# Query features in one buffer per half, and experts' weights split straight into SBUF

## The chip, the core and the metric

The kernel runs on one core of a Trainium2 chip. The metric is the device time of one execution in microseconds (us); lower is better. Three executions of the kernel before took 1364.26, 1370.57 and 2954.26 us, so the median is 1370.57 us. One more execution, the one whose profile is read here, took 1361.14 us.

## The reference

The input `x` is 8 batches of 1024 tokens of 256 features. A layer norm gives `xn`; two branches read it, and their sum is added to `x`.

```python
# attention: 16 heads of 16; 64 random features per head
Q, K, V = heads(xn @ Wq + bq), heads(xn @ Wk + bk), heads(xn @ Wv + bv)
feat = lambda t: relu(einsum('bhsd,hfd->bhsf', t / norm(t), projection)) + 0.1
Qp, Kp = feat(Q), feat(K)
KV = einsum('bhsf,bhsd->bhfd', Kp, V);  K_sum = Kp.sum(axis=2)
attn = (einsum('bhsf,bhfd->bhsd', Qp, KV) / einsum('bhsf,bhf->bhs', Qp, K_sum)) @ Wo + bo
# mixture of experts: 8 experts 256 -> 1024 -> 256, each token goes to 2
probs = softmax(xf @ router_w.T);  k_probs, k_idx = top_k(probs, 2)
# a token's place in its expert is its rank among the tokens before it; beyond 2561 it is dropped
h = silu(buf[e] @ w1[e]);  y = h @ w2[e]
out = x + attn + (xn + sum over the two experts of k_probs * y)
```

## The kernel before

**Numbers.** Each float32 operand of a matmul is held as two float16 parts, high and low, and three passes (high times high, high times low, low times high) are summed in PSUM. So every operand has to be split: ScalarE writes the high part and VectorE the difference.

**Stage one, attention.** One turn for each batch `b` (`pe_turn`, `act_turn`, `dve_turn`, `pool_turn`, `sp_turn`, one for each engine). The first part of a turn finishes attention of batch `b`, the second prepares batch `b + 1`: projections, norms, the sum over keys. Query features (16 heads as 8 pairs, for each half of 512 tokens) are made by TensorE in four banks (L849), taken by ScalarE (`q_relu`, L558) and VectorE (`q_low`, L1380) into `rq`, and read again by TensorE in `attend` (L863), one of eight tiles of 128 tokens at a time; VectorE adds each product to a constant part (`constant_part`, L1389; `attend_drain`, L1396). `rq` holds one half, so attends of the first half have to be over before features of the second are written. The small results of TensorE go through a ring of three banks, whose order is the list `BODY`.

After the last attend VectorE works out where each token goes in its expert (`place`, L1341 to L1359). GpSimd then scatters 16 records for a batch (`scatter`, L1100), refines the norms of the next batch's second half (`norm_refine`, L1088 to L1093), and only then can VectorE divide those values by the norms (`v_over_norm`, L1309).

**Experts' weights.** Each expert is four pieces of 128 x 1024 float32, 512 KB each. In turn `b` the four pieces of expert `b` are loaded into two buffers (`w_load`, L409), split by ScalarE (`w_high`, L531) and VectorE (`w_low`, L1274) into two further buffers, and stored to DRAM (`w_store`, L414). At the end of stage one eight loads of 2 MB each bring them back (L517) into `we`, an area that attention's buffers had until then.

**Stage two, experts.** Tiles `t` of 256 rows (64 of them), then of 128 (7). GpSimd loads the tile's row numbers (`meta_load`, L1169), gathers the rows (`gather`, L1177), and adds the results to the output (`add_out`, L1184). SyncE turns the gathered rows with DMA transposes (`rows_turn`, L465). TensorE computes `hidden(t)` (L991) and after it `expert_out(t - 1)` (L1007). ScalarE does `silu(t)` (L669) and then `y_scale(t - 1)` (L679); VectorE splits the hidden values (`hidden_split`, L1553 and L1555). All of it is static per engine, in program order. GpSimd's order matters below; its loop reads

```python
for u in range(LASTG if last else GRP):
    t = g * GRP + u
    if not (last and u >= LASTG - 3):
        gather(t + 3, u + 3)
    if not (first and u == 0):
        hold(pool, added, 16 * done(t))
    if not (last and u >= LASTG - 4):
        meta_load(t + 4, u + 4)
    ...
    add_out(t, u)
```

and `add_out(t)` begins with `hold(pool, my_read, done(t + 1))`, a wait for `y_scale(t)`. `hold` is an ordinary wait on a semaphore.

## Time and profile before

| what | value |
|---|---|
| median of the three executions | 1370.57 us |
| the profiled execution | 1361.14 us |
| its span | 1359.5 us |
| seven turns of attention (0 to 6) and their prologue | 0 to 556.5 us |
| last turn and passage to the experts | 556.5 to 618.0 us |
| experts' stage | 618.0 to 1359.5 us |
| busy over the span: TensorE, VectorE, GpSimd, ScalarE | 86%, 61%, 51%, 46% |

The shares are means over two stages with different limits. In the stage of the experts TensorE is busy nearly all the time, and the chain of work that ended last goes through its lines L991 and L1007 for half of the span. In a turn of attention VectorE is the busiest engine, and the chain changes between VectorE, TensorE and GpSimd. The span begins with the first instruction and ends with the last, and 1.64 us of the execution's time lie outside it. "Idle before" beside an instruction is how long its engine had done nothing, and the name after the arrow is what it waited for; "issue" means nothing that the profile shows.

### The profile page before, as it was taken

Reading aid. Unit: us, or ns where it says so; the run is one execution under the profiler, and the core shown is the slowest. Engines: PE = TensorE matmul, PEld = TensorE weight load, DVE = VectorE, ACT = ScalarE, POOL = GpSimd, SP = SyncE. Lnnn points to the kernel's source line nnn. Section 1 sums busy time; section 2 is a strip of 40 time slices with the busy share of each in tenths; the row PEclk is TensorE's granted clock in tenths of the full one; section 3 lists DMA queues with packets and bytes.
Section 4 is the critical chain, followed back from the end, with each engine's and each line's share of the span. In section 5 each row is a group of like instructions: output and inputs, shape, how many; then the busy total and the mean of one; then the engine's idle time right before and its main releaser. Section 6 shows DMA issues by size and latency. Waiting matters only on the chain.

```text
span 1359.5 us, 37786 instructions
## 1 busy us (share of the span) xinstructions
PE 1166.7 (86%) x14168; PEld 942.9 (69%) x14168; DVE 826.6 (61%) x1953; ACT 618.8 (46%) x1101; POOL 697.4 (51%) x646
## 2 busy tenths in 40 slices
PE   4678787878787878547999999999999999999986
PEld 2546464545464545236878888888888888888875
DVE  6789999989999997743344444444444444444432
ACT  3567676777676767322222332233323332333221
POOL 3328282818181818351465555555555555555442
PEclk9779898989898989578999999999999999999999
DMA  4106060516151505059754444455544444444440
GB/s 146 53 33 188 33 188 33 186 35 187 34 184 37 156 33 185 36 171 297 219 89 78 75 76 79 75 79 75 76 75 79 73 79 75 76 78 77 67 55 10
DMA packets 150984, 131.84 MB, mean 97 GB/s; under 512 B 88897, under 2 KB 139330, under 8 KB 149794
## 3 DMA queue, kind: packets, MB, share of 16 engines
q1 hardware_dynamic: 118530, 94.66, 24.6%
q0 software_dynamic: 32288, 34.78, 16.1%
q8 instruction: 127, 2.08, 0.7%
q14 instruction: 39, 0.32, 0.1%
HBM read 60.90 MB, written 51.69 MB: 83 GB/s over the span
## 4 chain that ended last, share of the span: by engine, by line
PE 62%; DVE 16%; POOL 10%; issue 7%; ACT 2%; DMA 2%; SPq 0%; DVEq 0%; ACTq 0%; POOLq 0%
PE bank L1007 26%; PE bank L991 26%; POOL slot_table L1100 7%; DVE area L1380 4%; PE bank L863 3%; PE bank L849 2%; PE bank L832 1%; PE bank L804 1%; DMA area<-experts_split 1%; DVE area L1371 1%; POOL area L1088 1%; PE bank L743 1%; DVE area L1405 1%; PE bank L889 1%; DVE area L1282 1%
## 5 line engine op out<-in xcount | busy, mean ns | idle before, releaser
L991 PE MATMUL bank<-area 128*128 128x256 f16 (+1 forms) x3408 | 377.8, 269 | 22.3 <-DMA area<-xg 16.9
L1553 DVE TENSOR_SCALAR area<-area 128x512 f16<-128x512 f32 (+1 forms) x284 | 125.0, 440 | 419.5 <-ACT area L669 411.4
L991 PEld LDWEIGHTS bank<-area 128*128 x3408 | 325.0, 98 | 65.8 <-issue 24.8
L1007 PE MATMUL bank<-area 128*128 x3240 | 365.6, 273 | 5.0 <-DVE area L1555 5.0
L1007 PEld LDWEIGHTS bank<-area 128*128 128x128 f16 x3240 | 316.0, 98 | 43.3 <-issue 6.6
L1184 POOL DMA_INDIRECT out_dram<-area,mt x135 | 219.1, 1623 | 226.1 <-ACT area L679 194.7
L1100 POOL DMA_INDIRECT slot_table<-area x128 | 148.1, 1157 | 213.2 <-DVE dump_f L1359 173.0
L669 ACT ACTIVATE area<-bank 128x512 f32<-128x512 f32 (+1 forms) x284 | 163.6, 576 | 189.7 <-PE bank L991 188.0
L679 ACT ACTIVATE area<-bank,mt 128x256 f32<-128x256 f32 x135 | 56.9, 470 | 319.7 <-PE bank L1007 319.7
L1555 DVE SCALAR_TENSOR_TENSOR area<-area 128x512 f16<-128x512 f32 (+1 forms) x284 | 189.5, 667 | 9.8
L1177 POOL DMA_INDIRECT xg<-xn_split,mt x135 | 136.0, 1007 | 43.1 <-issue 40.5
L1169 POOL DMA_DIRECT2D mt<-slot_table x71 | 52.8, 743 | 90.0 <-issue 90.0
L558 ACT ACTIVATE area<-bank 128x512 f16<-128x512 f32 x128 | 66.9, 601 | 70.1 <-PE bank L863 47.4
L743 PE MATMUL bank<-area,w_hl 128*128 128x512 f16 x384 | 89.8, 392 | 1.3 <-ACT area L576 1.3
L1380 DVE SCALAR_TENSOR_TENSOR area<-bank,area 128x512 f16<-128x512 f32 x128 | 79.5, 683 | 8.8 <-ACT area L558 7.5
L863 PEld LDWEIGHTS bank<-area 128*128 128x128 f16 x1536 | 44.8, 105 | 47.0 <-issue 28.6
L863 PE MATMUL bank<-area 128*128 128x34 f16 x1536 | 47.0, 190 | 34.1 <-issue 18.4
L743 PEld LDWEIGHTS bank<-area,w_hl 128*128 128x128 f16 x384 | 37.6, 100 | 46.5 <-issue 7.6
L1061 POOL TENSOR_TENSOR area<-area 128x1024 f16<-128x1024 f32 x16 | 34.9, 2182 | 52.9 <-ACT area L570 52.9
L849 PE MATMUL bank<-area,p_hl 32*128 32x512 f16 x384 | 42.3, 445 | 15.1 <-DVE area L1380 14.9
L768 PE MATMUL bank<-w_hl,area 128*128 128x264 f16 x384 | 50.0, 277 | 5.9 <-ACT area L605 5.9
L768 PEld LDWEIGHTS bank<-w_hl,area 128*128 128x128 f16 x384 | 35.5, 98 | 27.9 <-ACT area L605 7.9
(190 smaller groups left out, 1362.8 us busy)
## 6 DMA issues: line engine op xcount, KB each, us to landing
area<-in_w_dram SPq DMA_DIRECT2D x32, 512.0 KB, 5.5
experts_split<-area SPq DMA_DIRECT2D x32, 512.0 KB, 5.1
area<-experts_split SPq DMA_DIRECT2D x8, 2048.0 KB
area<-in_x_dram SPq DMA_DIRECT2D x16, 512.0 KB, 7.1
xn_split<-area SPq DMA_DIRECT2D x16, 512.0 KB, 2.9
out_dram<-area SPq DMA_DIRECT2D x32, 256.0 KB
xg<-xn_split,mt POOLq DMA_INDIRECT x135, 2.9
area<-xg SPq DMA_TRANSPOSE x135
```

The costliest lines, as they stand in the source:

```text
L669: nc.scalar.activation(h32[j].rearrange("p a b -> p (a b)")[:, 0:n], big[j][:, 0:n], ACT.Silu, scale=1.0 / R_SCALE).then_inc(mh_silu, 1)
L743: mm = nc.tensor.matmul(big[n][:, :], w_hl[:, wl, k, c0:c0 + P], xT[half][:, xl * KC + k, :], start=(i == 0 and k == 0), stop=(i == 2 and ...
L768: mm = nc.tensor.matmul(dst[:, 0:D + E], xT[half][:, xl * KC + k, tl * P:(tl + 1) * P], w_hl[:, wl, k, 2 * D:], start=(i == 0 and k == 0), ...
L863: mm = nc.tensor.matmul(dst[:, p_ * KVW:(p_ + 1) * KVW], rq[:, p_, rl, tl * P:(tl + 1) * P], kv_hl[:, kl, p_, :], start=(i == 0), stop=(i ...
L991: mm = nc.tensor.matmul(big[j][:, i2 * n:(i2 + 1) * n], we[:, bass.ds(e * EXPERT + (k * 2048 + wl * 1024 + c * P), P)], moe_xT[t % XT][:, ...
L1007: mm = nc.tensor.matmul(yb[:, a * D:(a + 1) * D], hT[u % 2][:, c, hl, a * P:(a + 1) * P], we[:, bass.ds(e * EXPERT + off, D)], start=(c == ...
L1100: nc.gpsimd.indirect_dma_start(meta, bass.IndirectOffsetOnAxis(slot_i[:, k, t:t + 1], 0), rec[:, k, t, :], None).then_inc(meta_stored, 16)
L1177: nc.gpsimd.indirect_dma_start(xg[:, t % XR, a, :], None, xs, bass.IndirectOffsetOnAxis(mt[:, u % GRP, a, 0:1], 0)).then_inc(rows_in[t % X ...
L1184: nc.gpsimd.indirect_dma_start(orows, bass.IndirectOffsetOnAxis(mt[:, u % GRP, a, 0:1], 0), y_sb[u % 2][:, a, :], None, bounds_check=last_ ...
L1380: v.scalar_tensor_tensor(rq[:, p_, 1, :], big[n % BIG_BANKS][:, :], 0.0, rq[:, p_, 0, :], ALU.max, ALU.subtract).then_inc(qf_split, 1)
L1553: v.tensor_scalar(hi, h, H_SCALE, None, ALU.mult).then_inc(mh_step, 1)
L1555: v.scalar_tensor_tensor(lo, h, H_SCALE, hi, ALU.mult, ALU.subtract).then_inc(mh_split, 1)
```

## The change

1. `rq` becomes two buffers, one per half, 16 KB per partition more. The 16 pairs of features of both halves are now made in a row in four groups, and the eight attends follow. `BODY` changes to match. The buffers of the attention's output (`o_hl`, `oT`) lie in the first `rq`.
2. The copies of the split weights in DRAM are gone, with their stores, their loads and their two staging buffers. `w_high` and `w_low` write straight into `we`. The raw pieces get two buffers of their own.
3. As `we` is shared with attention's buffers except for expert 0's part, only expert 0 is split in stage one, one piece in each of the turns 0 to 3. The other 28 pieces are split in stage two, one per tile: piece `f = t + 4` (counting four pieces to an expert) in tile `t`. Their loads are issued by SyncE: pieces 4 and 5 in turns 2 and 3, and piece `t + 2` behind the transposes of tile `t`, from tile 4 on.
4. In the last turn `place` and the table of tiles come after all query features.

**ScalarE, from the start of the experts' stage.** L669 or L631 is `silu`, L679 or L641 `y_scale`, and L497 `w_high`. Before:

```order
L669 ACTIVATE area<-bank 128x512 [waits mh_split,mh_filled] x4
L679 ACTIVATE area<-bank,mt 128x256 [waits my_filled]
L679 ACTIVATE area<-bank,mt 128x256
L669 ACTIVATE area<-bank 128x512 [waits mh_split,mh_filled] x4
L679 ACTIVATE area<-bank,mt 128x256 [waits my_filled]
```

and now:

```order
L631 ACTIVATE area<-bank 128x512 [waits mh_split,mh_filled] x4
L497 ACTIVATE area<-w_raw 128x1024 [waits w_in1]
L641 ACTIVATE area<-bank,mt 128x256 [waits my_filled]
L641 ACTIVATE area<-bank,mt 128x256
L631 ACTIVATE area<-bank 128x512 [waits mh_split,mh_filled] x4
L497 ACTIVATE area<-w_raw 128x1024 [waits w_in0]
L641 ACTIVATE area<-bank,mt 128x256 [waits my_filled]
```

The copy of a weight piece, with a wait for its load, stands between `silu` of a tile and `y_scale` of the tile before.

**SyncE, tiles 4 to 6 of the experts' stage.** L449 is `rows_turn` and L406 `w_load`; before, only the transposes stood here.

```order
L449 DMA_TRANSPOSE area<-xg 128x4x128 [waits mh_filled,rows_in0]
L449 DMA_TRANSPOSE area<-xg 128x4x128
L406 DMA w_raw<-in_w_dram 128x4x256 [waits w_lo]
L449 DMA_TRANSPOSE area<-xg 128x4x128 [waits mh_filled,rows_in1]
L449 DMA_TRANSPOSE area<-xg 128x4x128
L406 DMA w_raw<-in_w_dram 128x4x256 [waits w_lo]
L449 DMA_TRANSPOSE area<-xg 128x4x128 [waits mh_filled,rows_in2]
```

Each load of a piece stands behind the two transposes of a tile, which wait for the gather of that tile.

**VectorE, the query part of a turn.** L1380 or L1341 is `q_low`, L1389 or L1350 `constant_part`, L1396 or L1357 `attend_drain`. Before:

```order
L1389 TENSOR_TENSOR area<-area 128x272 [waits attn_taken]
L1389 TENSOR_TENSOR area<-area 128x272 x3
L1396 TENSOR_TENSOR area<-bank,area 128x272 [waits attn_filled,dve_attn]
L1380 SCALAR_TENSOR_TENSOR area<-bank,area 128x512 [waits feat_relu] x8
L1396 TENSOR_TENSOR area<-bank,area 128x272 [waits attn_filled] x4
```

and now:

```order
L1341 SCALAR_TENSOR_TENSOR area<-bank,area 128x512 [waits feat_relu] x3
L1350 TENSOR_TENSOR area<-area 128x272 [waits attn_taken]
L1350 TENSOR_TENSOR area<-area 128x272 x3
L1357 TENSOR_TENSOR area<-bank,area 128x272 [waits attn_filled,dve_attn]
L1357 TENSOR_TENSOR area<-bank,area 128x272 [waits attn_filled] x7
```

The same instructions stand there; the eight drains have moved behind the last features.

The diff, cut to what the prediction speaks of:

```diff
--- before.py
+++ after.py
@@ -80,8 +80,8 @@
     return [("attn", n) for n in names]
 
 
-BODY = (attn("vsum", "kvT") + prep("xT0", "xT1") + attn("rank", "cn", "ab0", "ab1", "ab2", "ab3")
-        + prep("xT2", "xT3") + attn("ab4", "ab5", "ab6", "ab7") + prep("v0", "v1", "nrm0", "v2", "v3", "nrmT0") + attn("oT0", "oT1")
+BODY = (attn("vsum", "kvT") + prep("xT0", "xT1") + attn("rank", "cn") + prep("xT2", "xT3")
+        + attn("ab0", "ab1", "ab2", "ab3", "ab4", "ab5", "ab6", "ab7") + prep("v0", "v1", "nrm0", "v2", "v3", "nrmT0") + attn("oT0", "oT1")
         + attn("out0", "out1", "oT2", "oT3") + prep("nrm1", "v4", "v5", "nrmT1") + attn("out2", "out3")
         + prep("v6", "v7"))
 PREP = [u for u in BODY if u[0] == "prep"]
...
@@ -198,9 +197,10 @@
         tab_col = sb("tab_col", [P, 2], F32)
         xg = sb("xg", [P, XR, 2, 2 * D], F16)
 
-        AREA = 16384 + 166528 + 3072
+        AREA = 177792
         EXPERT = 4 * 2 * 1024
         area = sb("area", [P, AREA // 4], F32)
+        w_raw = [sb(f"w_raw{i}", [P, 1024], F32) for i in range(2)]
         cursor = [EXPERT // 2]
 
         def view(shape, dt):
@@ -232,7 +232,7 @@
         rk_near = view([2, KC, 512], F32)
         rk_far = xg.rearrange("p a b c -> p (a b c)").bitcast(F32).rearrange("p (t m n) -> p t m n", t=2, m=KC)
         rk = [rk_near, rk_far]
-        rq = view([PAIRS, 2, HS], F16)
+        rq = [view([PAIRS, 2, HS], F16) for _ in range(2)]
         kvt = view([256], F32)
         cs_b = view([H, HD + 1], F32)
         kvf = view([PAIRS, KVW], F32)
...
@@ -394,24 +391,19 @@
 
         w1_rows = w1.rearrange("e k f -> (e k) f")
         w2_rows = w2.rearrange("e f d -> (e f) d")
-        ws_rows = wsplit.rearrange("e p c h n -> (e p) c (h n)")
+        we_parts = we.rearrange("p (e c h n) -> p e c h n", e=E, c=4, h=2)
 
         def w_load(sp, e, c):
 
             if c < 2:
                 src = w1_rows[bass.ds(e * D + c * P, P), :]
-                dst = w_raw[c % 2]
+                dst = w_raw[c % 2][:, :]
             else:
                 src = w2_rows[bass.ds(e * FF + (c - 2) * 4 * P, 4 * P), :].rearrange("(c p) d -> p c d", p=P)
                 dst = w_raw[c % 2].rearrange("p (c d) -> p c d", c=4)
-            if c >= 2:
+            if e > 0 or c >= 2:
                 hold(sp, w_lo, e * 4 + c - 1)
             sp.dma_start(dst, src).then_inc(w_in[c % 2], 16)
-
-        def w_store(sp, e, c):
-            dst = ws_rows[bass.ds(e * P, P), c, :]
-            hold(sp, w_lo, e * 4 + c + 1)
-            sp.dma_start(dst, w_st[c % 2].rearrange("p h n -> p (h n)")).then_inc(w_out[c % 2], 16)
 
         def x_load(sp, b, half):
 
@@ -441,20 +433,12 @@
             if body:
                 xs_store(sp, b + 1, 0)
                 xs_store(sp, b + 1, 1)
-            w_store(sp, b, 0)
-            w_load(sp, b, 2)
-            w_store(sp, b, 1)
-            w_load(sp, b, 3)
             out_store(sp, b, 0)
             out_store(sp, b, 1)
-            w_store(sp, b, 2)
-            if body:
-                w_load(sp, b + 1, 0)
-            w_store(sp, b, 3)
-            if body:
-                w_load(sp, b + 1, 1)
             out_store(sp, b, 2)
             out_store(sp, b, 3)
+            if b < 4:
+                w_load(sp, (b + 2) // 4, (b + 2) % 4)
 
         def rows_turn(sp, t):
 
@@ -500,35 +484,17 @@
             sp_turn(sp, B - 2, "body", x_next=False)
 
 
-            for n in range(2):
-                sp.wait_ge(w_out[n], 16 * 2 * (E - 1))
-            for e in range(E):
-                if e == 1:
-                    sp_turn(sp, B - 1, "tail")
-                    for n in range(2):
-                        sp.wait_ge(w_out[n], 16 * 2 * E)
-                    wait_read(sp, "attn", "out3", B - 1)
-                    for n in range(2):
-                        sp.wait_ge(out_stored[n], 16 * 2 * B)
-                    sp.wait_ge(meta_stored, 16 * TOPK * NT * B)
-                    wait_read(sp, "attn", "tab", B - 1)
-                if e > 0:
-                    sp.wait_ge(experts_in, 16 * e)
-                sp.dma_start(we[:, e * EXPERT:(e + 1) * EXPERT],
-                             wsplit[e].rearrange("p c h n -> p (c h n)")).then_inc(experts_in, 16)
-                if e > 0:
-                    rows_turn(sp, e - 1)
-            sp.wait_ge(experts_in, 16 * E)
-            for t in range(E - 1, MT):
+            sp_turn(sp, B - 1, "tail")
+            for t in range(MT):
                 rows_turn(sp, t)
-
-
-        def w_high(act, e, c, first=False):
+                if 4 <= t < 4 * (E - 1) + 2:
+                    w_load(sp, (t - 2) // 4 + 1, (t - 2) % 4)
+
+
+        def w_high(act, e, c):
 
             hold(act, w_in[c % 2], (e * 2 + c // 2 + 1) * 16)
-            if not (first and c < 2):
-                hold(act, w_out[c % 2], (e * 2 + c // 2) * 16)
-            nc.scalar.activation(w_st[c % 2][:, 0, :], w_raw[c % 2], ACT.Copy, scale=R_SCALE).then_inc(w_hi, 1)
+            nc.scalar.activation(we_parts[:, e, c, 0, :], w_raw[c % 2][:, :], ACT.Copy, scale=R_SCALE).then_inc(w_hi, 1)
 
         def qk_read_half(act, b, half, n0=0, n1=4):
 
...
@@ -621,14 +586,13 @@
             q_relu(act, b, 0, 4, PAIRS)
             if body:
                 xT_copy(act, phase, b + 1, 0)
+            act.wait_ge(vsum_ready, b + 1)
+            q_relu(act, b, 1, 0, 4)
             nc.scalar.copy(cn_b.rearrange("p h d -> p (h d)"), take(act, phase, "attn", "cn", b)[:, 0:H * (HD + 1)]) \
                 .then_inc(attn_taken, 1)
-            act.wait_ge(attn_filled, nth("attn", f"ab{HT - 1}", b))
-            q_relu(act, b, 1, 0, PAIRS)
+            q_relu(act, b, 1, 4, PAIRS)
             if body:
                 xT_copy(act, phase, b + 1, 1)
-            w_high(act, b, 0, first)
-            w_high(act, b, 1, first)
             if body:
                 qk_read_half(act, b + 1, 0, 0, 2)
             o_hi(act, b, 0)
...
@@ -712,11 +674,13 @@
             wait_read(act, "attn", "out3", B - 1)
             for n in range(2):
                 act.wait_ge(out_stored[n], 16 * 2 * B)
-                act.wait_ge(w_out[n], 16 * 2 * E)
+                act.wait_ge(xs_stored[n], 16 * B)
 
             def group(g, first=False, last=False):
                 for u in range(LASTG if last else GRP):
                     silu(act, g * GRP + u, u, first and u == 0)
+                    if g * GRP + u < 4 * (E - 1):
+                        w_high(act, (g * GRP + u) // 4 + 1, u % 4)
                     if not (first and u == 0):
                         y_scale(act, g * GRP + u - 1, u - 1 + GRP, first and u <= 2)
 
...
@@ -933,20 +897,17 @@
                 x_transpose(pe, phase, b + 1, 0)
             q_features(pe, b, 0, 1)
             count_ranks(pe, phase, b)
+            q_features(pe, b, 1, 0)
             dst = small_ap(phase, "attn", "cn", b, pe)
             pe.wait_ge(kvf_ready, b + 1)
             nc.tensor.matmul(dst[:, 0:PAIRS * KVW], cfeat[:, :], kvf.rearrange("p a c -> p (a c)"),
                              start=True, stop=True).then_inc(attn_filled, 1)
-            for t in range(HT - 1):
-                attend(pe, phase, b, t)
-            q_features(pe, b, 1, 0)
-            if not body:
-                table_turn(pe, phase, b)
-            attend(pe, phase, b, HT - 1)
             if body:
                 x_transpose(pe, phase, b + 1, 1)
             q_features(pe, b, 1, 1)
-            for t in range(HT, NT):
+            for t in range(NT):
+                if t == HT - 1 and not body:
+                    table_turn(pe, phase, b)
                 attend(pe, phase, b, t)
             if not body:
                 o_transpose(pe, phase, b, 0)
...
@@ -1271,7 +1232,7 @@
         def w_low(dve, e, c):
 
             dve.wait_ge(w_hi, e * 4 + c + 1)
-            v.scalar_tensor_tensor(w_st[c % 2][:, 1, :], w_raw[c % 2], R_SCALE, w_st[c % 2][:, 0, :],
+            v.scalar_tensor_tensor(we_parts[:, e, c, 1, :], w_raw[c % 2][:, :], R_SCALE, we_parts[:, e, c, 0, :],
                                    ALU.mult, ALU.subtract).then_inc(w_lo, 1)
 
         def qk_halves(dve, b, half, n0=0, n1=4):
...
@@ -1435,20 +1396,17 @@
             kv_build(dve, phase, b)
             q_low(dve, b, 0, 4, PAIRS)
             place_read(dve, phase, b)
+            q_low(dve, b, 1, 0, 4)
+            constant_part(dve, b, 0)
+            q_low(dve, b, 1, 4, PAIRS)
+            constant_part(dve, b, 1)
             if not body:
                 place(dve, b, first)
                 tile_table(dve)
-            constant_part(dve, b, 0)
-            for t in range(HT - 1):
+            for t in range(NT):
                 attend_drain(dve, phase, b, t)
-            if not body:
-                table_read(dve, phase, b)
-            constant_part(dve, b, 1)
-            attend_drain(dve, phase, b, HT - 1)
-            q_low(dve, b, 1, 0, 4)
-            q_low(dve, b, 1, 4, PAIRS)
-            for t in range(HT, NT):
-                attend_drain(dve, phase, b, t)
+                if t == HT - 2 and not body:
+                    table_read(dve, phase, b)
             normalise(dve, b, 0)
             if body:
                 place(dve, b, first)
...
@@ -1621,10 +1577,12 @@
                 for u in range(LASTG if last else GRP):
                     t = g * GRP + u
                     hidden_split(dve, t, u)
+                    if t < 4 * (E - 1):
+                        w_low(dve, t // 4 + 1, t % 4)
 
             for n in range(2):
                 dve.wait_ge(out_stored[n], 16 * 2 * B)
-                dve.wait_ge(w_out[n], 16 * 2 * E)
+                dve.wait_ge(xs_stored[n], 16 * B)
             for g in range(NG - 1):
                 group(g)
             group(NG - 1, last=True)
```

## Rows read from the trace of the kernel before

**Rows 1.** Busy time by stage: stretch, its length, each engine's busy us, granted clock.

```profile
282.20:350.50 68.30, 53.16 (x941) 36.73 (x939) 62.08 (x168) 48.98 (x86) 35.60 (x35) 0.93 0.36 110
618.00:1359.50 741.50, 722.87 (x6648) 641.07 (x6648) 313.90 (x568) 221.56 (x420) 396.14 (x328) 0.99 0.48 87
```

**Rows 2.** Timeline of VectorE, turn of batch 3: start, us, what, idle before.

```profile
309.02 2.35 DVE L1274 SCALAR_TENSOR_TENSOR area<-area 128x1024 f16<-128x1024 f32 x2
...
329.00 1.33 DVE L1274 SCALAR_TENSOR_TENSOR area<-area 128x1024 f16<-128x1024 f32 x1
...
335.42 0.55 DVE L1309 RECIPROCAL area<-area 128x64 f32<-128x64 f32 x1 [1.69 <-POOL area L1093]
```

**Rows 3.** Timeline of GpSimd, the same turn.

```profile
303.60 1.06 POOL L1100 DMA_INDIRECT slot_table<-area  x1 [22.07 <-DVE dump_f L1359]
...
310.18 2.03 POOL L1100 DMA_INDIRECT slot_table<-area  x1 [0.30 <-issue]
...
329.33 1.31 POOL L1088 TENSOR_TENSOR area<-area 128x128 f32<-128x128 f32 x1
...
332.22 0.47 POOL L1088 TENSOR_TENSOR area<-area 128x128 f32<-128x128 f32 x1
...
334.78 0.54 POOL L1093 TENSOR_SCALAR area<-area 128x128 f32<-128x128 f32 x1
```

**Rows 4.** Timeline of VectorE and TensorE, query part of the same turn.

```profile
286.45 1.14 DVE L1396 TENSOR_TENSOR area<-bank,area 128x272 f32<-128x272 f32 x3
...
287.51 1.49 DVE L1389 TENSOR_TENSOR area<-area 128x272 f32<-128x272 f32 x4
...
292.43 2.48 DVE L1380 SCALAR_TENSOR_TENSOR area<-bank,area 128x512 f16<-128x512 f32 x4 [0.42 <-ACT area L558]
295.89 0.44 DVE L1396 TENSOR_TENSOR area<-bank,area 128x272 f32<-128x272 f32 x1 [0.98 <-PE bank L863]
...
297.93 0.44 DVE L1396 TENSOR_TENSOR area<-bank,area 128x272 f32<-128x272 f32 x1 [0.24 <-PE bank L863]
...
295.01 2.88 PE L863 MATMUL bank<-area 128*128 128x34 f16 x96 [2.04 <-issue]
```

**Rows 5.** Timeline of ScalarE and GpSimd, one tile of the experts' stage.

```profile
705.45 0.84 ACT L679 ACTIVATE area<-bank,mt 128x256 f32<-128x256 f32 x2 [4.64 <-PE bank L1007]
706.57 1.67 POOL L1184 DMA_INDIRECT out_dram<-area,mt  x1 [2.38 <-ACT area L679]
708.54 1.58 POOL L1184 DMA_INDIRECT out_dram<-area,mt  x1 [0.30 <-issue]
710.42 1.02 POOL L1177 DMA_INDIRECT xg<-xn_split,mt  x1 [0.31 <-issue]
711.75 0.99 POOL L1177 DMA_INDIRECT xg<-xn_split,mt  x1 [0.30 <-issue]
715.93 0.84 ACT L679 ACTIVATE area<-bank,mt 128x256 f32<-128x256 f32 x2 [4.64 <-PE bank L1007]
```

**Rows 6.** Timeline of SyncE's queue: transposes of that tile, and of an earlier stretch.

```profile
714.57 2.50 SPq L465 DMA_TRANSPOSE area<-xg  x2
...
677.40 10.83 SPq L465 DMA_TRANSPOSE area<-xg  x4
```

**Rows 7.** The page's list of DMA issues, and the load's line alone.

```profile
area<-in_w_dram SPq DMA_DIRECT2D x32, 512.0 KB, 5.5
...
DMA to landing us min/median/max: 4.2/5.5/6.2
```

**Rows 8.** ScalarE's copy of a piece (`w_high`), its line alone: ns min, median, max.

```profile
L531 ACT ACTIVATE area<-area x32: 1057/1091/1104, 90.1 to 599.3; 128x1024 f16<-128x1024 f32 x32
```

**Rows 9.** Timeline, passage into the experts' stage and its first tiles.

```profile
598.90 1.03 POOL L1177 DMA_INDIRECT xg<-xn_split,mt  x1 [2.29 <-DMA mt<-slot_table]
...
618.10 7.45 PE L991 MATMUL bank<-area 128*128 128x256 f16 x48 [16.91 <-DMA area<-xg]
...
627.15 5.10 PE L991 MATMUL bank<-area 128*128 128x256 f16 x45 [1.61 <-issue]
...
682.60 7.09 PE L991 MATMUL bank<-area 128*128 128x256 f16 x48 [2.75 <-issue]
```

39 lines of the change are left out of this document (15 added, 24 removed).

## The prediction

> **What bounds the kernel now.** I read the busy time by stage first. A turn of attention takes 68.3 us, and VectorE works 62.1 of them; the experts' stage takes 741.5 us, and TensorE works 722.9 of them, at full clock [rows 1]. So a saving on VectorE can count in the first stage, and anything that stops TensorE counts in the second. The timelines tell what a turn's cycle is made of. GpSimd starts its scatter at 303.60, when `place` is over, and ends `norm_refine` at 335.32 [rows 3]; VectorE is idle for the last 1.69 us of that, waiting for GpSimd [rows 2]. So 31.7 us of the 68.3 belong to GpSimd, and the other 36.6, from L1309 to the next `place`, to VectorE with its partners. In the experts' stage a tile lasts 715.93 - 705.45 = 10.48 us [rows 5], which is TensorE's work of two times 48 matmuls; everything else has to fit beside it.
>
> **Attention: the copies that leave.** Four `w_low` leave a turn (three in turns 0 to 3), two of them in 2.35 us and the others at 1.33 or less [rows 2], near 5 us of VectorE. They all stand between `place` and L1309, where VectorE already ends before GpSimd. The cover is GpSimd's 31.7 us: VectorE will wait for it some 6.6 us instead of 1.69, and the direct gain is zero. The copies of ScalarE and the stores and loads of SyncE wait on nothing in a turn: zero too. There is an indirect gain. A scatter that took 1.06 us took 2.03 while `w_low` ran, and a step of `norm_refine` 1.31 instead of 0.47 [rows 3]: 1.8 us of a turn that could go. Other work of VectorE moves into these places, so I take 1.1 and keep 0 and 1.8 as ends.
>
> The Trainium skill (GPSIMD Engine Reference, Key points) says that GpSimd shares its SBUF interfaces with VectorE and contends with VectorE instructions that have two SBUF inputs. `w_low` is such an instruction, and the two rows agree; by the rule alone the gain would be the whole 1.8 us a turn.
>
> **Attention: features in a row.** VectorE's instructions between L1371 and L1405 stay the same, so only its gaps can go: 0.42, 0.98 and three of 0.24 [rows 4], 2.1 us a turn. But the ring has three banks: TensorE can run only three attends ahead, while VectorE is still at the features and the second constant part (1.49 us). The fourth attend starts when the first is drained. A drain costs 1.14 / 3 = 0.38 us, an attend 2.88 / 4 = 0.72 [rows 4], so the last five drains come at TensorE's pace and cost 5 x (0.72 - 0.38) = 1.7 us of new gaps. That leaves 0.4 a turn, with 0 and 2.1 as ends; I take 0.6. ScalarE copies the second half's transposed rows last now; that holds back the second and third attend only, before VectorE asks for them. With 1.1 and 0.6, seven turns give **12 us**, from 0 to 27.
>
> **Passage to the experts.** In the last turn `place` comes behind eight more `q_low` (2.48 for four) and two constant parts (1.49 each) [rows 4]: 8 us later, and so the first gather starts at 606.9 instead of 598.90 [rows 9]. From a tile's first gather to its transposes' issue it is 714.57 - 710.42 = 4.2 us [rows 5, 6], and from that issue at 677.40 [rows 6] to the matmul that waited for it at 682.60 [rows 9] 5.2 us. TensorE starts at about 606.9 + 4.2 + 5.2 = 616.3, against 618.10 now, where the transposes stood in a queue with 2 MB of weights. **1.8 us** gained. The loads of 2 MB also stopped TensorE by 1.61 us, by 2.75 us, and by 1.85 us of lower clock after the second gap, when 48 matmuls took 7.09 us instead of half a tile's 10.48 [rows 9, 5]: **6.2 us** gained.
>
> **Experts: the new wait.** Here the change puts a load into a circle. ScalarE's `w_high` of piece `t + 6` stands in tile `t + 2`, ahead of `y_scale(t + 1)`. Its load is behind the transposes of tile `t + 4` on SyncE. Those wait for `gather(t + 4)`, which GpSimd issues behind `add_out(t)`, which waits for `y_scale(t)`. So each `y_scale` waits for a load that can't be issued before the `y_scale` one tile earlier is over. The length of this loop by the rows:
>
> - end of `y_scale` at 706.29 to the end of the transposes' issue at 714.57 + 2.50 = 717.07, over two `add_out` and two gathers: 10.78 us [rows 5, 6];
> - the load of 512 KB, issue to landing: 5.5 us [rows 7];
> - `w_high`: 1.09 us [rows 8];
> - `y_scale`: 0.84 us [rows 5], and 0.2 for two handoffs.
>
> Together 18.4 us, against 10.48 for the tile. Already the first item is longer than a tile: in the old timing ScalarE starts `y_scale` at 715.93, before the load could even be issued at 717.07. Nothing on the way has slack, since GpSimd was waiting for ScalarE (2.38 us idle) [rows 5]. The loop is closed 26 times (pieces 6 to 31, the last ahead of `y_scale(26)`): 26 x (18.4 - 10.48) = 206 us. At its end TensorE has done a hidden and an output of a tile more than it would have at the same `y_scale`, 10.48 us, but tile 30's rows are late by about 4; 6 us come back. **Loss: 200 us.** Ends: a load that lands in 4.2 us [rows 7] makes the loop 17.1 and the loss 172 - 10 = 162; one that queues behind the transposes for the 2.7 us that these take to land after their issue (682.60 - 677.40 - 2.50) makes it 21.1 and the loss 276. I take 5.5, since that was measured with a store of the same size just ahead in the queue. VectorE's 28 `w_low` (1.2 us) lie in its idle time, 428 us of the stage [rows 1]: zero.
>
> **Sum.** 1361.1 - 12 - 1.8 - 6.2 + 200 = 1541 us against the profiled execution. Of the executions shown, the two near it are 3 and 9 us above it, and 4 us more make the forecast **1545 us**.
>
> **Rivals.** *The clock binds instead.* In the loop TensorE works 10.5 us of 18.4 and is idle for the rest. After a gap of 2.75 us the next 48 matmuls took 7.09 instead of 5.24 us, after one of 16.91 us 7.45 [rows 9]: a tile begins at the lower of the two clock levels (1.2 GHz of 2.4) and is back at the upper within its first half. With these rows a tile takes 12.7 us of work and still fits in 18.4. If the whole tile stayed low, it would take 20.96 us and set the period: 26 x 10.48 - 6 = 266, in all about 1611 us. Against it: no row after a gap shows it. Chance 0.08.
>
> The Trainium skill (TensorE: Matmul & The Clock Gate, HAM oscillation) says that a loop in which matmuls wait for a DMA each time starts every burst throttled, and pays for it each time. The rows agree on the start of a burst; by the rule each tile pays 2 us, which the loop's idle time covers, and only its extreme case gives this rival.
>
> *The loads are early enough*, the case on the other side. If the loop were shorter than 10.48 us, TensorE would never stop, and what is left are the gains: 1361.1 - 20 + 4 = 1345 us. The point where this decides is the loop's length; it would need the load to be issued 8 us sooner than the order of SyncE and GpSimd allows, say because a wait that I read as `y_scale(t)` is one for an earlier tile. What speaks for it: ScalarE and VectorE have room in the experts' stage, 222 and 314 us busy of 741 [rows 1]. Against it: 717.07 is past 715.93. Chance 0.06.
>
> *The loop closes only part of the time*, some 1400 to 1480 us: 0.03.
>
> **How the numbers follow.** The forecast has 0.83 and its own range, with the ends of all terms, is 1485 to 1631; both ends at once are unlikely, and 1490 to 1612 holds about nine tenths of it and most of the clock's case. A change under 2% can't be told from none here. The early loads' 1345 lies at that bound, so its chance goes half to faster and half to the same: 0.03 faster, 0.03 the same, 0.94 slower.
>
> **What would show it.** `y_scale` pairs 18.4 us apart in the tiles up to 26 and 10.5 after them; ScalarE idle ahead of the copies L497, released by the load; about 6 us of TensorE's idle time per tile, and a clock under 1 in these 26 tiles; turns of about 66.5 us in which VectorE waits some 6 us for GpSimd at L1270. A period near 21 with TensorE always busy would be the clock's case, and 10.5 from the first tile would make the forecast wrong as a whole.

## The result and the profile after

The changed kernel takes 1518.63 us (median of 9 runs, 1516.27 to 1523.23) against 1365.87 us before (median of 10 runs, from 1363.27 us; one run of 2954.26 us is left out of the ratio). It is **slower by 11.2%**: the ratio is 1.1115 with an interval of 1.1097 to 1.1132. The profiled execution took 1520.62 us with a span of 1519.0, against 1361.14 and 1359.5 before. The forecast was 1545 us, from 1490 to 1612.

By stage, with columns as in [rows 1]: a turn of attention, the experts' stage up to the last weight piece, and the rest of it.

```profile
341.56:409.58 68.02, 57.21 (x941) 39.95 (x937) 58.01 (x164) 45.89 (x82) 33.30 (x36) 0.85 0.16 49
606.55:1082.40 475.85, 355.98 (x2736) 292.48 (x2736) 152.16 (x253) 106.92 (x197) 173.22 (x133) 0.85 0.37 75
1082.40:1519.00 436.60, 421.54 (x3912) 372.42 (x3912) 185.38 (x344) 129.68 (x252) 240.83 (x198) 0.99 0.43 70
```

The turn is as long as before (68.02 against 68.30 us), although VectorE works 4 us less in it. The experts' stage takes 912.45 us instead of 741.5. Its last 436.6 us look like [rows 1]: TensorE busy for 97%, clock 0.99. The first 475.85 us are different: TensorE is idle for 120 of them and its granted clock is 0.85.

On the page, the lines of TensorE's busy tenths and of its clock (slices of 38 us), the group of the copies L497, and the loads:

```profile
PE   4588879788787863977776777776799999999997
PEclk9888979798888976988888878888999999999999
...
L497 ACT ACTIVATE area<-w_raw 128x1024 f16<-128x1024 f32 x32 | 34.0, 1061 | 356.2 <-DMA w_raw<-in_w_dram 356.2
...
w_raw<-in_w_dram SPq DMA_DIRECT2D x32, 512.0 KB, 3.7
```

Slices 18 to 29 read 6 or 7 for TensorE, with a clock of 7 or 8 in nearly all of them; then both read 9 up to the last slice. ScalarE works 34 us in L497 and is idle for 356 us ahead of it, always for a load of `w_raw`. Idle time of an engine off the path would cost nothing. Whether this does, the timeline of one tile tells (start, us, engine, line, idle before):

```profile
704.43 2.50 SPq L449 DMA_TRANSPOSE area<-xg  x2
706.98 0.59 SPq L406 DMA_DIRECT2D w_raw<-in_w_dram  x1
710.73 1.06 ACT L497 ACTIVATE area<-w_raw 128x1024 f16<-128x1024 f32 x1 [13.44 <-DMA w_raw<-in_w_dram]
711.69 0.82 ACT L641 ACTIVATE area<-bank,mt 128x256 f32<-128x256 f32 x2
712.41 2.06 ACT L631 ACTIVATE area<-bank 128x512 f32<-128x512 f32 x4
712.80 1.81 POOL L1145 DMA_INDIRECT out_dram<-area,mt  x1 [8.90 <-ACT area L641]
713.25 7.06 PE L952 MATMUL bank<-area 128*128 128x256 f16 x48 [4.82 <-DVE area L1235]
...
717.04 1.24 POOL L1138 DMA_INDIRECT xg<-xn_split,mt  x1 [0.31 <-issue]
...
721.38 2.50 SPq L449 DMA_TRANSPOSE area<-xg  x2
723.92 0.59 SPq L406 DMA_DIRECT2D w_raw<-in_w_dram  x1
727.71 1.06 ACT L497 ACTIVATE area<-w_raw 128x1024 f16<-128x1024 f32 x1 [13.24 <-DMA w_raw<-in_w_dram]
728.67 0.82 ACT L641 ACTIVATE area<-bank,mt 128x256 f32<-128x256 f32 x2
```

This is the forecast's circle, engine by engine: `y_scale` (711.69), `add_out` (712.80), the gather (717.04), the transposes (721.38), the load (723.92), `w_high` (727.71), and the next `y_scale` (728.67), 16.98 us after the first. Every step but the issue of the next gather is released by the one before. Over the 26 periods `y_scale` comes every 17.55 us on average (from 624.56 to 1080.89), between 16.7 and 18.65. The page puts TensorE's 4.82 us on VectorE's `w_low` (L1235). A wait for several semaphores is put down to the event that came last; by the program's order what frees TensorE's bank is `silu` (L631, 712.41), which ScalarE can only begin when `w_high` and `y_scale` are over. That last step is my reading; in experiment 1 below, where the loop is no longer the longer one, all of this idle time is gone.

**Where the 159.5 us of the span are.** The medians differ by 152.8 us. The profile of the kernel before is of a quick execution at a mean granted clock of 0.940; 28 later ones of the same kernel, beside the experiments, have a median of 1367.4 us and clocks of 0.921 to 0.934. So the small differences between these two profiles, outside of the experts' stage, may be off by a few us. Counted between marks that both traces have:

| stretch | before | after | difference |
|---|---|---|---|
| start to the first turn's copy of `kvt` | 68.73 | 67.57 | -1.2 |
| turns 0 to 5 | 412.2 | 409.9 | -2.3 |
| turn 6, to the copy in the last turn | 69.68 | 63.90 | -5.8 |
| from there to TensorE's first expert matmul | 67.5 | 65.2 | -2.3 |
| experts' stage | 741.4 | 912.45 | +171 |

The last line is 26 x (17.55 - 10.48) = +184, less 6.2 for the stops of [rows 9] that are gone, less 6 to 7 at the loop's end, where `y_scale` follows once after 2.6 us (1080.89, 1083.52) and the next two periods are 10.99 and 11.52.

**The passage.** GpSimd's first gather and TensorE's start, to be set beside [rows 9]:

```profile
597.06 1.03 POOL L1138 DMA_INDIRECT xg<-xn_split,mt  x1 [1.72 <-DMA mt<-slot_table]
...
606.55 3.81 PE L952 MATMUL bank<-area 128*128 128x256 f16 x17 [16.36 <-DMA area<-xg]
```

From gather to matmul it is 9.5 us, where 4.2 + 5.2 had been forecast; before it was 19.2.

**Attention.** GpSimd and VectorE in the turn of batch 4, beside [rows 3] and [rows 2]:

```profile
370.39 1.07 POOL L1061 DMA_INDIRECT slot_table<-area  x1 [22.48 <-DVE dump_f L1320]
371.76 1.64 POOL L1061 DMA_INDIRECT slot_table<-area  x1 [0.30 <-issue]
...
392.94 0.45 POOL L1049 TENSOR_TENSOR area<-area 128x128 f32<-128x128 f32 x1 [0.73 <-DVE area L1180]
...
381.62 0.75 DVE L1243 SCALAR_TENSOR_TENSOR area<-bank,bqk_w,area 128x512 f16<-128x512 f32 x1 [0.47 <-ACT area L506]
...
400.21 0.55 DVE L1270 RECIPROCAL area<-area 128x64 f32<-128x64 f32 x1 [1.16 <-POOL area L1054]
```

The scatter's 2.03 us and the 1.31 us of `norm_refine` are gone, and GpSimd's leg, from the first scatter to L1270's release, is 29.8 us instead of 31.8. VectorE still waits only 1.16 us for GpSimd, not 6 (0.63 us in turns 0 to 3): it now waits for ScalarE's reads of the projections (L506, four times over 0.4 us), and GpSimd waits 0.73 us for VectorE. Most of what the leg gives, the query part takes back. Its window in this turn (from the copy of `kvt` to the end of `place`), first after, then before:

```profile
341.56:370.00 28.44, 22.18 (x310) 14.16 (x303) 24.20 (x59) 17.34 (x30) 4.25 (x2) 0.77 0.12 39
```

```profile
344.39:371.50 27.11, 18.16 (x300) 11.66 (x300) 24.12 (x60) 19.17 (x32) 4.25 (x2) 0.87 0.12 41
```

Much the same work, but a granted clock of 0.77 instead of 0.87, TensorE busy for 22.2 instead of 18.2 us, and 1.3 us more. Counted over turns 0 to 5, the leg is 1.3 us shorter on average (1.0 in turns 0 to 3, where one `w_low` is left, and 2.0 in turns 4 and 5), and the query part, up to the first scatter, is 0.9 us longer (0.1 to 1.5).

### The profile page after: what moved, and what is told of

Same layout as the page of the kernel before. It is cut to its first block, busy times and chain, and to the rows that moved or that the text cites. A ratio compares the mean times of both kernels' runs of the same rounds, so it can differ in the third digit from the quotient of the medians.

```text
span 1519.0 us, 37703 instructions
## 1 busy us (share of the span) xinstructions
PE 1233.5 (81%) x14168; PEld 972.4 (64%) x14168; DVE 822.1 (54%) x1953; ACT 608.4 (40%) x1101; POOL 699.2 (46%) x646
## 4 chain that ended last, share of the span: by engine, by line
PE 28%; issue 19%; POOL 11%; DMA 1%; DVE 1%; POOLq 1%; ACT 0%; SPq 0%
PE bank L952 14%; PE bank L968 14%; POOL out_dram L1145 6%; POOL xg L1138 3%; POOL mt L1130 1%; POOL slot_table L1061 1%; POOLq L1128 0%; DMA xg<-xn_split,mt 0%; DVE area L1511 0%; DMA w_raw<-in_w_dram 0%; SPq L449 0%; DVE area L1509 0%; DMA area<-xg 0%; ACT area L631 0%; DMA out_dram<-area,mt 0%
## 5 line engine op out<-in xcount | busy, mean ns | idle before, releaser
L952 PE MATMUL bank<-area 128*128 128x256 f16 (+1 forms) x3408 | 428.4, 290 | 138.2 <-DVE area L1235 119.9
L952 PEld LDWEIGHTS bank<-area 128*128 x3408 | 348.8, 106 | 212.6 <-issue 147.4
L1145 POOL DMA_INDIRECT out_dram<-area,mt x135 | 229.4, 1699 | 390.1 <-ACT area L641 358.7
L1061 POOL DMA_INDIRECT slot_table<-area x128 | 138.0, 1078 | 221.5 <-DVE dump_f L1320 181.2
L1235 DVE SCALAR_TENSOR_TENSOR area<-w_raw,area 128x1024 f16<-128x1024 f32 x32 | 40.3, 1258 | 310.5 <-ACT area L497 310.5
L631 ACT ACTIVATE area<-bank 128x512 f32<-128x512 f32 (+1 forms) x284 | 155.0, 581 | 116.0 <-PE bank L952 113.9
L497 ACT ACTIVATE area<-w_raw 128x1024 f16<-128x1024 f32 x32 | 34.0, 1061 | 356.2 <-DMA w_raw<-in_w_dram 356.2
L1138 POOL DMA_INDIRECT xg<-xn_split,mt x135 | 142.1, 1053 | 42.6 <-issue 40.2
L641 ACT ACTIVATE area<-bank,mt 128x256 f32<-128x256 f32 x135 | 56.7, 468 | 193.2 <-PE bank L968 188.6
L1341 DVE SCALAR_TENSOR_TENSOR area<-bank,area 128x512 f16<-128x512 f32 x128 | 79.5, 683 | 18.8 <-ACT area L524 18.1
L813 PE MATMUL bank<-area,p_hl 32*128 32x512 f16 x384 | 49.8, 476 | 26.3 <-DVE area L1341 24.1
L504 ACT ACTIVATE area<-bank,bqk_w 128x512 f32<-128x512 f32 x64 | 44.5, 695 | 48.8 <-PE bank L707 48.5
L827 PEld LDWEIGHTS bank<-area 128*128 128x128 f16 x1536 | 44.9, 105 | 25.5 <-ACT area L542 18.2
```

Of the source, the lines that this page charges most:

```text
L631: nc.scalar.activation(h32[j].rearrange("p a b -> p (a b)")[:, 0:n], big[j][:, 0:n], ACT.Silu, scale=1.0 / R_SCALE).then_inc(mh_silu, 1)
L827: mm = nc.tensor.matmul(dst[:, p_ * KVW:(p_ + 1) * KVW], rq[half][:, p_, rl, tl * P:(tl + 1) * P], kv_hl[:, kl, p_, :], start=(i == 0), st ...
L952: mm = nc.tensor.matmul(big[j][:, i2 * n:(i2 + 1) * n], we[:, bass.ds(e * EXPERT + (k * 2048 + wl * 1024 + c * P), P)], moe_xT[t % XT][:, ...
L1061: nc.gpsimd.indirect_dma_start(meta, bass.IndirectOffsetOnAxis(slot_i[:, k, t:t + 1], 0), rec[:, k, t, :], None).then_inc(meta_stored, 16)
L1138: nc.gpsimd.indirect_dma_start(xg[:, t % XR, a, :], None, xs, bass.IndirectOffsetOnAxis(mt[:, u % GRP, a, 0:1], 0)).then_inc(rows_in[t % X ...
L1145: nc.gpsimd.indirect_dma_start(orows, bass.IndirectOffsetOnAxis(mt[:, u % GRP, a, 0:1], 0), y_sb[u % 2][:, a, :], None, bounds_check=last_ ...
```

## The experiments

**Is the loop the cause, and is it its length?** Theory: the load is issued one trip too late, so that each `y_scale` hangs on the one a tile earlier. Rivals: ScalarE's position of the copy as such, more work on ScalarE and VectorE, traffic, or the clock. Four kernels, run together; the kernel before took 1367.40 us there.

*Experiment 1: every load of stage two one tile earlier* (the piece still arrives in the same buffer, behind the same wait for `w_low`).

```diff
-                if 4 <= t < 4 * (E - 1) + 2:
-                    w_load(sp, (t - 2) // 4 + 1, (t - 2) % 4)
+                if 3 <= t < 4 * (E - 1) + 1:
+                    w_load(sp, (t - 1) // 4 + 1, (t - 1) % 4)
```

> The changed kernel with one edit: SyncE issues the load of piece t + 3 behind the transposes of tile t (from tile 3 on), where it issued piece t + 2; every load, copy and transpose stays. Loop theory: a y_scale now waits for a load that hangs on the y_scale two tiles earlier, so the loop of some 17 us covers two tiles, under 2 x 10.48, and TensorE never stops: 1518.6 - 177 = about 1342 us, period 10.5. Rival (the weights' traffic and the 56 copies slow the stage wherever they stand): all of it is still in the stage, so about 1519 us. Rival (TensorE's clock): between them only if TensorE still stops.

Measured: 1344.99 us (1344.19 to 1347.81), ratio 0.9838 [0.9784, 0.9891]. One tile's time in its timeline, what the copies L497 waited for in all, and a window over 25 tiles:

```profile
702.72 0.84 ACT L641 ACTIVATE area<-bank,mt 128x256 f32<-128x256 f32 x2 [3.70 <-PE bank L968]
...
713.20 0.84 ACT L641 ACTIVATE area<-bank,mt 128x256 f32<-128x256 f32 x2 [3.70 <-PE bank L968]
```

```profile
  DMA w_raw<-in_w_dram: 14.9, 12
```

```profile
635.00:903.00 268.00, 268.00 (x2457) 240.22 (x2456) 146.87 (x229) 108.03 (x179) 152.99 (x129) 1.00 0.60 126
```

The period is 10.48 us again, `y_scale` is released by TensorE, and TensorE is busy for 268.00 of 268.00 us at a clock of 1.00, with all the copies and loads in the same window. The same bytes, the same copies, the same engines: 174 us less by two lines. The loop is now closed over two tiles; 17.5 / 2 is less than 10.48.

*Experiment 2: `w_high` behind `y_scale` in ScalarE's tile.* The loads stay late.

```diff
-                    if g * GRP + u < 4 * (E - 1):
-                        w_high(act, (g * GRP + u) // 4 + 1, u % 4)
                     if not (first and u == 0):
                         y_scale(act, g * GRP + u - 1, u - 1 + GRP, first and u <= 2)
+                    if g * GRP + u < 4 * (E - 1):
+                        w_high(act, (g * GRP + u) // 4 + 1, u % 4)
```

> The changed kernel with one edit on ScalarE only: in a tile, silu, then y_scale of the tile before, then the copy of the weight piece; the loads stay where they were. Loop theory: the loop from y_scale(t) now runs over the load, the copy (1.06), silu (2.4) and ends in y_scale(t + 2): 11.4 + 3.7 + 1.06 + 2.4 + 0.84 = 19.4 us for two tiles, just under 20.96, so about 1342 us. If the loads as such (their time on the queues) were the cause: about 1519 us, since not one DMA moves.

Measured: 1345.96 us (1344.95 to 1347.88), ratio 0.9848 [0.9793, 0.9903]. Its timeline, and what L497 waited for:

```profile
680.20 0.84 ACT L641 ACTIVATE area<-bank,mt 128x256 f32<-128x256 f32 x2
...
697.18 1.06 ACT L497 ACTIVATE area<-w_raw 128x1024 f16<-128x1024 f32 x1 [5.66 <-DMA w_raw<-in_w_dram]
698.14 2.04 ACT L631 ACTIVATE area<-bank 128x512 f32<-128x512 f32 x4
701.16 0.84 ACT L641 ACTIVATE area<-bank,mt 128x256 f32<-128x256 f32 x2 [0.98 <-PE bank L968]
705.88 1.06 ACT L497 ACTIVATE area<-w_raw 128x1024 f16<-128x1024 f32 x1 [3.88 <-DMA w_raw<-in_w_dram]
...
711.64 0.84 ACT L641 ACTIVATE area<-bank,mt 128x256 f32<-128x256 f32 x2 [2.76 <-PE bank L968]
```

```profile
  DMA w_raw<-in_w_dram: 142.6, 26
```

Here the copy still waits for its load 26 times, 142.6 us in sum, and it costs nothing. It isn't that nothing stands behind it: `silu` does, and the next `y_scale`. But the `y_scale` that it holds up is now the one two tiles after the one on which its load hangs, as the expectation says. From 680.20 to 701.16 are two tiles, 20.96 us, and the last 0.98 of them `y_scale` waits for TensorE, so the circle has taken 20.0: it fits, with 1 us to spare. So it wasn't the waiting that cost 170 us, but what was queued behind the waiting copy.

*Experiments 3 and 4: `w_high` done twice*, the second time behind a wait for the first; in 3 with the late loads, in 4 with the early ones.

```diff
+            if e > 0:
+                nc.scalar.activation(we_parts[:, e, c, 0, :], w_raw[c % 2][:, :], ACT.Copy, scale=R_SCALE).then_inc(w_again, 1)
+                act.wait_ge(w_again, (e - 1) * 4 + c + 1)
             nc.scalar.activation(we_parts[:, e, c, 0, :], w_raw[c % 2][:, :], ACT.Copy, scale=R_SCALE).then_inc(w_hi, 1)
```

> The changed kernel with the high copy of each of the 28 pieces of the experts' stage done twice (the second waits for the first), 1.06 + about 0.15 us more of ScalarE a tile. Loop theory: the copy lies on the loop, so 26 x 1.2 = 31 us more: about 1550 us, period 18.8. If TensorE's work at a lower clock or VectorE set the period, ScalarE's idle time (over half of the stage) hides it: about 1519 us.

> The early loads together with the double copies. Loop theory: off the path, so as the early loads alone within 2 us, about 1342 us. If copies cost their time wherever they stand: 28 to 34 us over the early loads alone.

Measured: 1550.77 us (1546.77 to 1557.51), ratio 1.1361 [1.1291, 1.1431], with late loads; 1344.22 us (1341.87 to 1345.99), ratio 0.9834 [0.9778, 0.9890], with early ones. The timeline of ScalarE in the first (the line numbers are shifted by four; L499 and L501 are the two copies, L645 `y_scale`):

```profile
714.09 1.06 ACT L499 ACTIVATE area<-w_raw 128x1024 f16<-128x1024 f32 x1 [13.78 <-DMA w_raw<-in_w_dram]
715.18 1.06 ACT L501 ACTIVATE area<-w_raw 128x1024 f16<-128x1024 f32 x1
716.14 0.82 ACT L645 ACTIVATE area<-bank,mt 128x256 f32<-128x256 f32 x2
...
734.56 0.82 ACT L645 ACTIVATE area<-bank,mt 128x256 f32<-128x256 f32 x2
```

A copy of 1.06 us, added inside the loop, adds 32 us in the medians and 26.1 us in the spans; the mean period goes from 17.55 to 18.54 us, 1.0 more. Outside the loop the same 28 copies add nothing, where ScalarE has room. If TensorE's clock had set the period, a microsecond more on ScalarE would have been swallowed in experiment 3. That rival falls, and so does ScalarE's load as a cause.

**What do the parts in attention give?** Four more kernels run together, beside 1367.35 us for the kernel before (21 runs).

*Experiment 5: the kernel before, with `w_low` cut to 2 of 1024 columns* (the low parts of the weights are left out, so the operation's time goes and its waits stay). Two operations at the start, not shown here, fill the rest of the two buffers with zeros.

```diff
-            v.scalar_tensor_tensor(w_st[c % 2][:, 1, :], w_raw[c % 2], R_SCALE, w_st[c % 2][:, 0, :],
+            v.scalar_tensor_tensor(w_st[c % 2][:, 1, 0:2], w_raw[c % 2][:, 0:2], R_SCALE, w_st[c % 2][:, 0, 0:2],
```

> The kernel before, with each w_low cut to 2 of its 1024 columns (the low parts of the experts' weights are left out, but for those), about 4.4 us of VectorE less in each of the eight turns, nothing moved. Theory that GpSimd's scatter and norm_refine cover it: VectorE's saving is not seen, only the scatter's contention goes, 1 to 2 us a turn, so 8 to 15 us less: about 1354 us against 1366. Rival (VectorE bounds the whole turn, being busy 62 of 68 us): 8 x 4.4 = 35 us less, about 1331 us.

Measured: 1358.83 us (1356.73 to 1362.51, 8 runs), ratio 0.9942 [0.9919, 0.9965], 8.5 us less. Three rows of GpSimd, in the turn of [rows 3]:

```profile
306.91 1.07 POOL L1100 DMA_INDIRECT slot_table<-area  x1 [22.32 <-DVE dump_f L1359]
...
313.50 0.96 POOL L1100 DMA_INDIRECT slot_table<-area  x1 [0.30 <-issue]
...
329.58 0.45 POOL L1088 TENSOR_TENSOR area<-area 128x128 f32<-128x128 f32 x1 [0.70 <-DVE area L1219]
```

The fifth scatter takes 0.96 us, not 2.03, the step of `norm_refine` 0.45, not 1.31, and the leg from 306.91 to the release at 336.8 is 29.9 us, about as in the changed kernel. VectorE was relieved of some 34 us in all (32 x (1.22 - 0.15)), and 8.5 came out, 1.2 us for each of seven turns: most of the direct gain is hidden. That these 8.5 us are the shorter leg is argued, not shown by turn. In this profile (of the slowest of the eight runs) the legs of turns 0 to 5 are 1.8 us shorter on average, but the query part is 0.8 us longer and the stretch behind L1309 1.3 us longer, against the quick profile of the kernel before. The query part in the turn of these rows:

```profile
278.35:306.91 28.56, 21.13 (x314) 12.85 (x307) 24.49 (x59) 19.38 (x32) 3.05 (x2) 0.82 0.11 38
```

It takes 28.56 us at a clock of 0.82, where the kernel before had 27.9 at 0.88, though its buffers and its order of features are those of the kernel before.

*Experiment 8: experiment 1 again, beside the next one.*

> The version with the early loads once more, beside the one with the old order on the same chip: 1345 us, and 13 us above the old order if the reading holds, 4 us below it if the rival does.

Measured: 1343.89 us (1342.16 to 1345.29, 6 runs), ratio 0.9827 [0.9801, 0.9852].

*Experiment 6: experiment 1 with the old order of the query part*, and with `place` ahead of the constant parts and features in the last turn as before. The two buffers stay.

```diff
-BODY = (attn("vsum", "kvT") + prep("xT0", "xT1") + attn("rank", "cn") + prep("xT2", "xT3")
-        + attn("ab0", "ab1", "ab2", "ab3", "ab4", "ab5", "ab6", "ab7") + prep(...
+BODY = (attn("vsum", "kvT") + prep("xT0", "xT1") + attn("rank", "cn", "ab0", "ab1", "ab2", "ab3")
+        + prep("xT2", "xT3") + attn("ab4", "ab5", "ab6", "ab7") + prep(...
...
+            if not body:
+                place(dve, b, first)
+                tile_table(dve)
+            constant_part(dve, b, 0)
+            for t in range(HT - 1):
+                attend_drain(dve, phase, b, t)
+            if not body:
+                table_read(dve, phase, b)
+            constant_part(dve, b, 1)
+            attend_drain(dve, phase, b, HT - 1)
             q_low(dve, b, 1, 0, 4)
-            constant_part(dve, b, 0)
             q_low(dve, b, 1, 4, PAIRS)
-            constant_part(dve, b, 1)
-            if not body:
-                place(dve, b, first)
-                tile_table(dve)
-            for t in range(NT):
+            for t in range(HT, NT):
                 attend_drain(dve, phase, b, t)
```

> The version with the early loads, with the order of the kernel before in the query part (three attends, features, an attend, features, four attends; in the last turn place ahead of the second half's features); the two feature buffers stay. Reading of the profile after, that features in a row cost 1.1 us a turn and put place 8 us later in the last turn: 7 x 1.1 plus 4 to 8 us at the passage, so 1345 - 13 = about 1332 us. Rival (features in a row are a gain, as forecast, 0.6 us a turn): about 1349 us.

Measured: **1336.03 us** (1335.33 to 1338.07, 6 runs), ratio 0.9770 [0.9745, 0.9796]: 7.9 us less than experiment 8, where 13 were expected, and the fastest version of all. The six turns from the first copy of `kvt` to the seventh take 408.8 us here and 409.4 there, so the order of features is worth nothing within a turn in either direction. And its query part has the longer time and the low clock too:

```profile
343.14:371.80 28.66, 21.39 (x311) 12.67 (x312) 24.10 (x59) 17.02 (x30) 4.25 (x2) 0.76 0.12 39
```

So the 1.3 us there don't come from the new order, as I had supposed when I expected 13. The gain lies in the passage, 8.0 us. (The spans of the two profiles differ by only 5.3, as the prologue of this one is 2.5 us longer.) First gather and first expert matmul of experiment 8, then of experiment 6:

```profile
596.84 1.03 POOL L1138 DMA_INDIRECT xg<-xn_split,mt  x1 [1.73 <-DMA mt<-slot_table]
...
605.94 13.09 PE L952 MATMUL bank<-area 128*128 128x256 f16 x96 [15.79 <-DMA area<-xg]
```

```profile
589.35 1.03 POOL L1140 DMA_INDIRECT xg<-xn_split,mt  x1 [2.37 <-DMA mt<-slot_table]
...
600.29 13.47 PE L954 MATMUL bank<-area 128*128 128x256 f16 x96 [7.68 <-DMA area<-xg]
```

From the copy of `kvt` in the last turn (541.38 and 543.73) to the gather it is 55.5 us and 45.6; to the matmul 64.6 and 56.6. I had put the move of `place` at 8 us: it is 9.8 at the gather and 8.0 at the matmul.

*Experiment 7: the kernel before, with expert 0's load of 2 MB behind the last turn's stores.*

```diff
-                if e == 1:
+                if e == 0:
                     sp_turn(sp, B - 1, "tail")
+                if e == 1:
```

> The kernel before, with the 2 MB load of expert 0 issued behind the last turn's stores and not ahead of them. Theory that this load holds up TensorE and GpSimd in the last turn (4.1 us between norms and the sums over keys that the changed kernel doesn't have): that stretch shortens from 10.6 to about 6.5 us. At the passage one more load of 2 MB (8.7 us) then stands ahead of the transposes or beside them, so in all 1366 - 4 + 0 to 9 = 1362 to 1371 us. Rival (the stretch is longer for another reason, for instance the copies' work): it stays at 10.6 us.

Measured: 1368.84 us (1363.65 to 1371.95, 10 runs), ratio 1.0007 [0.9987, 1.0027]. TensorE's rows ahead of the copy of `kvt` in the last turn, before (the load of expert 0 had been issued at 538.78) and in this experiment:

```profile
542.24 0.33 PE L832 MATMUL bank<-xg,area 128*32 128x64 f32 x9 [2.96 <-issue]
...
548.65 1.91 PE L832 MATMUL bank<-xg,area 128*32 128x64 f32 x58 [2.72 <-issue]
```

```profile
548.73 0.33 PE L833 MATMUL bank<-xg,area 128*32 128x64 f32 x9 [2.38 <-issue]
```

The second of the two stops is gone with the load and the first is not; the stretch from VectorE's reciprocal (L1309, here L1310) to the copy shrinks from 10.56 to 7.43 us, against 6.45 in the changed kernel. So, in one profile of each, the load accounts for 3.1 of the 4.1 us. The total shows nothing of it; where the rest of this kernel takes it back was not followed. What the first stop is stays open, too.

## Why the prediction was right

**The step that decided, the loop, held in its form and in its last and first tile.** It is closed 26 times, released at each step by the engine named, and gone from the 27th on (periods of 2.63, 10.99, 11.52 and then 10.48 us). Its terms, measured as means over the 26 periods:

| term | forecast | measured |
|---|---|---|
| end of `y_scale` to the end of the transposes' issue | 10.78 | 12.0 (11.3 to 13.4) |
| load, issue to landing | 5.5 | 3.7 (3.3 to 4.2) |
| `w_high` | 1.09 | 1.06 |
| `y_scale` and handoffs | 1.04 | 0.8 |
| period | 18.4 | 17.55 |

**The mis-sized term is the load.** The forecast took 5.5 us, measured where a store of 512 KB stood just ahead of the load in SyncE's queue [rows 7]; behind two transposes the same bytes land in 3.7, below the forecast's lower end of 4.2. That end was the minimum of a row from another neighbourhood, and in the loop it is the maximum. That the neighbour in the queue makes the difference is my reading; no run moved the load behind a store. GpSimd's and SyncE's part was 1.2 us longer: 0.6 in the tile shown, since an `add_out` took 1.81 us instead of 1.67 and a gather 1.24 instead of 1.02, and more in others, where among other things the issue of the two transposes took up to 3.8 us instead of 2.50. So two errors met: the load alone makes 26 x 1.8 = 47 us too much, and the longer way takes 32 of them back, which is luck; the handoffs make the rest. The period is 0.85 us shorter than forecast, and 26 of them make 22 us, most of the 26 between forecast and median.

**The clock.** The row after a gap is as forecast: 48 matmuls in 7.06 us after 4.82 us idle (7.09 before, [rows 9]), against 5.40 for the second half of the same tile. The granted clock of these 7 us, in two stretches:

```profile
713.25:716.60 3.35, 3.35 (x16) 2.37 (x17) 3.25 (x7) 1.22 (x3) 3.05 (x2) 0.50 0.35 39
716.60:720.10 3.50, 3.50 (x34) 3.12 (x32) 0.74 (x2) 0.00 (x0) 2.36 (x3) 0.99 0.48 78
```

So the burst starts at the lower level, 1.2 GHz of 2.4, and is back at the upper within its first half. With the 5.40 that is 12.5 us of work in a period of 17; it stays hidden, as experiment 3 shows. The Trainium skill (TensorE: Matmul & The Clock Gate, HAM oscillation) says that such a loop pays the slow start with each burst; the trace agrees on the start, and nothing is paid where the burst has idle time to grow into.

**The direct gain of VectorE's copies, zero: right, by another road.** I forecast that VectorE would then wait some 6 us for GpSimd. It waits 0.6 to 1.2 us, and the rest has turned into waits for ScalarE and into an earlier end of GpSimd's leg. That what frees 5 us in a covered engine only uncovers the next engine is right; which one it uncovers I had wrong.

**The indirect gain: right in size, lost again in the sum.** 1.1 us a turn was forecast, 0 to 1.8. GpSimd's leg is 1.3 us shorter on average in turns 0 to 5, and experiment 5, with the cause alone, gives 8.5 us in all, 1.2 for each of seven turns. The Trainium skill (GPSIMD Engine Reference, Key points) has the cause, GpSimd's SBUF interfaces shared with VectorE's instructions of two SBUF inputs; the trace agrees, with 2.03 and 1.31 us down to 0.96 and 0.45 in experiment 5. Yet six turns of the changed kernel are only 2.3 us shorter, as the query part is 0.9 us longer on average at a lower granted clock.

**Features in a row: 0.6 forecast, nothing found.** The five gaps of 0.24 us at the last drains are there as I worked out, but experiment 6 against 8 gives 0.1 us a turn at most, the other way. Nothing gained is the lower end of the range of 0 to 2.1.

**Passage: right.** The later `place` (7.4 us at the gather, counted from the copy of `kvt`, where 8 was forecast) and the shorter way from gather to matmul (9.5 us where 9.4 was forecast) came as forecast. So did the stops of 6.2 us: without the loop the experts' stage takes 735.2 us (experiment 8, from 605.94) against 741.5. What I had not seen is 4.1 us in the last turn's preparation, where expert 0's load of 2 MB no longer runs. Experiment 7 ties 3.1 of them to that load.

**Attention's sum: right by luck in part.** 12 us were forecast for it, and up to the copy of `kvt` in the last turn it is 9.3. But only 2.3 of them come in turns 0 to 5, where the two forecast causes would have given 10. 1.2 lie ahead of the first turn, and 4.1 are the stretch in turn 6 that had not been forecast.

**The range.** The ends of the prediction's terms, added up on 1361.1 + 4, give 1492 and 1633 us and not the 1485 and 1631 that it names. The stated range, 1490 to 1612, doesn't hang on it.

**Open:** why the granted clock in the query part is 0.69 to 0.83 in the turns of the changed kernels, and 0.88 in turns 1 to 6 of the profile before. It isn't the order of the features (experiment 6), and experiment 5 shows that the two buffers aren't needed for it: its turns have 0.74 to 0.82. What experiment 5 and the changed kernels share is that `w_low` is gone or short in a turn; no run isolated more. A part of it may be no property of the change at all, since single profiles vary. In experiment 7, which leaves these turns alone, three of turns 1 to 6 have 0.88 and the others 0.74, 0.75 and 0.82; its six turns took 419.0 us, against 412.2 in the profile of the kernel before and 413.8 in that of experiment 5, which is the faster kernel in the median.

## What to carry to other kernels

Before an operation that waits for a transfer is put into an engine's fixed order, follow the circle: what is queued behind it, who waits for that, and whether the transfer's own issue stands behind one of these. Add up the circle and divide by the number of iterations that it spans; that quotient against the period of the busiest engine decides. Here 17.5 us over one tile cost 171 us, and 17.5 us over two tiles, a change of two lines, cost nothing and made the whole change a gain: 1345 us, and 1336 with the table built early, over 1367. The first is 1.6%, under 2% but with an interval that leaves out 1; the second is 2.3%.

For a transfer's duration look for a row with the same neighbours in its queue, not only the same size: here 5.5 us had been taken and 3.7 came. The time that goes on an engine which is covered by another is worth only what it does to that other one.
